# Recommender tower with a compressed interaction network: tile 0 ahead of the weight folds, a fifth table picked by matmul, a PSUM copy in another bank, and diagonals moved to ScalarE

**Trace summary.** One profiled execution on the slowest core, in us unless ns is written; L12 is line 12 of the kernel. 1 busy time (PEld: TensorE's weight loads), 2 busy tenths in 40 slices (PEclk: granted clock), 3 DMA queues, 4 the chain that ended last, 5 costly groups with the idle time before them and its releaser, 6 DMA issues.

```text
span 284.8 us, 5819 instructions
## 1 busy us (share of the span) xinstructions
PE 248.3 (87%) x2341; PEld 237.2 (83%) x2341; DVE 213.3 (75%) x463; ACT 137.5 (48%) x343; POOL 180.5 (63%) x183
## 2 busy tenths in 40 slices
PE   7799500499884999999999999999999999989896
PEld 7666300499784999999999999999999999989795
DVE  7747999999919997996999696999499859930000
ACT  2577600037900665277256717653772577147403
POOL 4787778788777777777777777777777772000000
PEclk9999955559996999999999999999999999999899
DMA  8834000000376102001110210120011011000100
GB/s 234 260 90 69 13 15 7 14 12 9 54 97 106 39 12 39 14 14 27 24 17 15 37 16 12 16 39 12 16 23 29 12 16 29 5 2 0 21 4 0
DMA packets 17786, 10.46 MB, mean 37 GB/s; under 512 B 6804, under 2 KB 17232, under 8 KB 17632
## 3 DMA queue, kind: packets, MB, share of 16 engines
q1 hardware_dynamic: 11088, 7.14, 9.2%
q0 software_dynamic: 5632, 2.89, 8.8%
q10 hardware_dynamic: 1040, 0.07, 0.3%
HBM read 9.41 MB, written 0.68 MB: 35 GB/s over the span
## 4 chain that ended last, share of the span: by engine, by line
PE 76%; DVE 10%; POOL 6%; ACT 3%; DMA 3%; issue 2%; DVEq 0%
PE ring L564 36%; PE z_bank L582 20%; POOL rows_e L298 6%; PE h_bank L605 5%; DVE pairs L432 4%; PE hot_p L549 3%; PE ring L593 3%; PE ring L595 3%; PE ring L597 3%; DVE cin L306 2%; PE h_bank L612 2%; DMA rows_e<-in_tbl_dram,ids_all 1%; DVE block_e L309 1%; ACT cubic_w L648 1%; DMA ids_all<-in_ids_dram 1%
## 5 line engine op out<-in xcount | busy, mean ns | idle before, releaser
L298 POOL DMA_INDIRECT rows_e<-in_tbl_dram,ids_all x176 | 179.7, 1021 | 56.0 <-issue 53.0
L564 PE MATMUL ring<-block_e,pairs 128*80 128x44 f32 (+1 forms) x1024 | 103.0, 270 | 26.5 <-DVE block_e L309 26.5
L564 PEld LDWEIGHTS ring<-block_e,pairs 128*80 128x80 f32 (+1 forms) x1024 | 102.1, 181 | 28.1 <-issue 28.1
L432 DVE TENSOR_TENSOR pairs<-emb_p,emb_t 128x512 f32<-128x512 f32 (+2 forms) x80 | 90.6, 1165 | 0.8
L582 PE MATMUL z_bank<-early,cubic_w 128*128 128x128 f32 x496 | 58.9, 281 | 2.6 <-ACT early L691 1.3
L582 PEld LDWEIGHTS z_bank<-early,cubic_w 128*128 128x128 f32 x496 | 57.6, 197 | 3.0 <-ACT cubic_w L648 1.5
L681 ACT ACTIVATE early<-ring 128x432 f32<-128x432 f32 x64 | 33.9, 530 | 47.2 <-PE ring L564 46.1
L309 DVE COPY block_e<-emb_p 32x160 f32<-32x160 f32 (+1 forms) x96 | 33.8, 352 | 2.2
L687 ACT ACTIVATE early<-ring 64x160 f32<-64x160 f32 x64 | 19.0, 296 | 20.4 <-PE ring L564 20.0
L697 ACT ACTIVATE z_sb<-z_bank,bias_z 128x128 f32<-128x128 f32 x8 | 2.9, 367 | 49.9 <-PE z_bank L586 49.9
L423 DVE STREAM_TRANSPOSE emb_t<-rows_e 128x256 f32<-128x256 f32 (+3 forms) x48 | 15.0, 350 | 14.1 <-DMA rows_e<-in_tbl_dram,ids_all 13.2
(11 more groups left out here) (78 smaller groups left out, 218.7 us busy)
## 6 DMA issues: line engine op xcount, KB each, us to landing
rows_e<-in_tbl_dram,ids_all POOLq DMA_INDIRECT x176, 2.4
early<-in_L_rec_W_dram SPq DMA_DIRECT2D x1, 1664.0 KB, 8.5
cin<-gram_rows SPq DMA_DIRECT2D x6, 250.0 KB
wt<-in_W_top_dram SPq DMA_DIRECT2D x2, 512.0 KB
gram_rows<-early SPq DMA_DIRECT2D x8, 80.0 KB, 2.1
pairs<-in_tbl_dram SPq DMA_DIRECT2D x4, 125.0 KB
pairs<-gram_rows SPq DMA_DIRECT2D x2, 250.0 KB
gram<-gram_rows SPq DMA_DIRECT2D x8, 56.0 KB
```

The costliest lines, as they stand in the source:

```text
L298: nc.gpsimd.indirect_dma_start(out=rows_e[:, k % 2, f * K:(f + 1) * K], out_offset=None, in_=tables[f], in_offset=bass.IndirectOffsetOnAxi ...
L432: nc.vector.tensor_tensor(dst, in0, in1, ALU.mult).then_inc(pairs_ready, 1)
L564: mm = nc.tensor.matmul(bank[0:rows, to:to + Q * cols], pairs[:, u, b, r0:r0 + rows], view(block_flat[u], b * Q * QS + f0, [QS, Q], [1, co ...
```

**Starting point.**

- median of 3 runs: 285.6 us (285.35 to 287.05)
- the profiled execution: time, span: 286.87 us, 284.8 us
- mean granted TensorE clock: 0.934
- PE, weight loads, DVE, ACT, POOL busy: 87%, 83%, 75%, 48%, 63%
- gathers on GpSimd: 176, mean 1021 ns, and an issue gap of about 0.3 us before each
- DVE pair products (L432): 80, 90.6 us
- DVE diagonals and copies (L309, block_e): 96, 33.8 us
- ACT diagonals (L669): 32, 648 ns each
- DVE one-hot columns (L409): 48, 482 ns each
- PE pick of table rows (L549), in the chain: 3% of the span
- PE waits for DVE's diagonals: 26.5 us in two waits, the longest 21.4 us

**Reference program.**

```
e  = stack([tbl_f[ids[:, f]] for f in 26], axis=1)            # (1024, 26, 32)
x1 = einsum('bik,bjk,hij->bhk', e, e, W1) + b1                # H = 128
x2 = einsum('bik,bjk,hij->bhk', x1, e, W2) + b2
z  = concat([x1, x2], axis=1).sum(-1)                         # (1024, 256)
h  = relu(concat([z, dense_ctx]) @ W_top1 + b_top1)           # 272 -> 512
h  = relu(h @ W_top2 + b_top2)                                # 512 -> 256
y  = h @ W_top3                                               # 256 -> 1
```

**Change tried.** Seven things are changed together. VectorE makes both parts of tile 0, both halves, before it folds weights. Its order within a tile is AU transposes, AU products of half 0, sums of the picked parts, T transposes, T products of half 0, then the same products for half 1. The second PSUM copy of the transposed T rows goes to the bank of the picked rows (t_p) and not to emb_p. A fifth table is picked by one-hot columns (field 18), so each tile gathers 21 fields. ScalarE writes the AU diagonals of both halves and the T diagonal of half 0, twelve instructions a tile for four; it also zeroes half of block_e at the start and issues the DMAs of the ids. The one-hot columns of tile 1 are made right after those of tile 0, later ones after the tile before. The folds run on the T fields and the cross terms first, and TensorE transposes the folded weights in that order, with a wait for each part. Tile 7 follows the same order on TensorE as tiles 1 to 6: layer 1 and 2 of tile 6 stand between and behind the halves of its moments.

```diff
-    RUNS = [(17, 1), (21, 3)]
-    PICKED = [f + 2 * i for f, n in RUNS for i in range(n)]
+    RUNS = [(17, 2, 1), (21, 3, 2)]
+    PICKED = [f + step * i for f, n, step in RUNS for i in range(n)]
...
-        hot_first = odd[0:XP, hot_first_at:hot_first_at + NX * CH * P // 2].bitcast(BF16)
+        hot_first = [odd[0:XP, at:at + NX * CH * P // 2].bitcast(BF16) for at in (hot_first_at, 0)]
...
         emb_p = ps("emb_p")
...
+        odd_zeroed = sem("odd_zeroed")
...
-            if k == 0:
-                return F_M0 + h * HALF
-            first = F_T1 + (k - 1) * PER_TILE
-            return first + C1 + h * HALF if k == TILES - 1 else first + h * (HALF + C1)
+            return F_M0 + h * HALF if k == 0 else F_T1 + (k - 1) * PER_TILE + h * (HALF + C1)
 
         def layer1_fill(k):
-            return F_T1 + k * PER_TILE + (HALF if k < TILES - 2 else 0)
+            return F_T1 + k * PER_TILE + (HALF if k < TILES - 1 else 0)
 
...
         EMB_AU, EMB = 5, 8
-        MADE_AU, MADE_H0, MADE = 14, 20, 26
+        MADE_AU, MADE_T = 5, 2
+        MADE_H0, MADE = MADE_AU + MADE_T, 2 * (MADE_AU + MADE_T) + Q
+        DIAG = 3 * Q
         N_INIT = Q + 1
         N_CONSTS = 1 + len(RUNS)
         N_W1, N_GW = 21, 3
-        N_FOLD1, N_FOLD2 = 35, 31
-        WARM_UP = (8, 14)
+        N_FOLD1, N_FOLD2, N_FOLD_T, N_FOLD_CROSS = 35, 31, 7, 8
+        WARM_UP = (8, 14, 14)
         N_SPLIT, N_RUNS = 5, len(RUNS)
 
         def rotations(n, d):
...
             sp.dma_start(bias_in[:, 0:1], b1.rearrange("(h a) -> h a", a=1)).then_inc(b_in, 16)
             sp.dma_start(bias_in[:, 1:2], b2.rearrange("(h a) -> h a", a=1)).then_inc(b_in, 16)
+            for x, f in enumerate(PICKED):
+                sp.dma_start(raw[:, x * CH * K:(x + 1) * CH * K],
+                             tables[f].rearrange("(p c) k -> p (c k)", c=CH)).then_inc(raw_in, 16)
+            sp.dma_start(w2_raw, w2.rearrange("h i l -> h (i l)")).then_inc(w2_in, 16)
             sp.dma_start(wt1[:, 0:2, :], w_top1[0:2 * P, :].rearrange("(c p) n -> p c n", p=P)).then_inc(mlp_in, 16)
 
             sp.wait_ge(padded, 2)
...
-                        x += n
-                    dve.wait_ge(row_ready, 1)
-                    copy(row_f[:], row_i[:], consts)
-            dve.wait_ge(zeroed, UNITS)
-            blocks = block_e[:].rearrange("p u b q f -> p (u b q f)")
-            for q in range(Q):
-                nc.vector.memset(view(blocks[q * K:(q + 1) * K], q * QS, [Q * QS, UNITS * UB], [QS - 1, 2]),
-                                 1.0).then_inc(init_ready, 1)
-            all_pairs = pairs[:].rearrange("p u b r -> p (u b r)")
-            def ones_row(tile):
-                at = tile * 2 * UB * RS + R_ONE
-                nc.vector.memset(view(all_pairs, at, [RS, 2 * UB]), 1.0).then_inc(init_ready, 1)
-            ones_row(0)
+            nc.vector.memset(block_e[:, 0], 0.0).then_inc(zeroed, 1)
+            dve.wait_ge(ids_in, 16)
+            x = 0
...
+                cells = view(cross, 0, [N_AU, GT], [GA, GA], [1, GA])
+                if term == 0:
+                    add(cells, view(cin, T0 * RW + X_AU, [RW, GT], [GA, GA], [1, GA]),
+                        view(cin, GA * RW + X_T, [1, GT], [GT, GA], [RW, GA]), signal)
+                else:
+                    add(cells, cells, view(cin, X_T + GA * GT, [1, GT], [RW, GA], [GT, GA]), signal)
             def fold(term, signal):
-                for row, n, f0, groups, l0, nl, x0, xi, xl in folds:
+                for g, (row, n, f0, groups, l0, nl, x0, xi, xl) in enumerate(folds):
+                    if g == 1:
+                        cross_cells(term, signal)
                     for d in range(term, n // 2 + 1):
                         for i, m, wrap in rotations(n, d):
                             j = i + d - wrap
@@ -375,12 +370,21 @@
                             src = view(cin, (f0 + of) * RW + x0 + with_ * xi,
                                        [GA * (RW + xi), groups], [xl, nl], [RW + xi, m])
                             add(dst, dst, src, signal)
-                cells = view(cross, 0, [N_AU, GT], [GA, GA], [1, GA])
-                if term == 0:
-                    add(cells, view(cin, T0 * RW + X_AU, [RW, GT], [GA, GA], [1, GA]),
-                        view(cin, GA * RW + X_T, [1, GT], [GT, GA], [RW, GA]), signal)
-                else:
-                    add(cells, cells, view(cin, X_T + GA * GT, [1, GT], [RW, GA], [GT, GA]), signal)
+            def ones_row(tile):
+                at = tile * 2 * UB * RS + R_ONE
+                nc.vector.memset(view(pairs[:].rearrange("p u b r -> p (u b r)"), at, [RS, 2 * UB]),
+                                 1.0).then_inc(init_ready, 1)
+            def init():
+                dve.wait_ge(zeroed, UNITS // 2)
+                dve.wait_ge(odd_zeroed, UNITS // 2)
+                blocks = block_e[:].rearrange("p u b q f -> p (u b q f)")
+                for q in range(Q):
+                    nc.vector.memset(view(blocks[q * K:(q + 1) * K], q * QS, [Q * QS, UNITS * UB], [QS - 1, 2]),
+                                     1.0).then_inc(init_ready, 1)
+                ones_row(0)
+                dve.wait_ge(init_ready, N_INIT)
 
             def part(j):
...
@@ -412,9 +419,9 @@
             def add_parts(k):
                 dve.wait_ge(hot_full, k + 1)
                 x = 0
-                for f, n in RUNS:
+                for f, n, step in RUNS:
...
 
                 if k:
                     dve.wait_ge(pairs_ready, k * MADE)
-                    dve.wait_ge(diag_ready, k * Q)
+                    dve.wait_ge(diag_ready, k * DIAG)
                 transposed(k, slots(0, GA), 0, GA)
                 transposed(k, slots(S_U, GA), GA, GA)
                 transposed(k, emb_p[:, 0:T0 * BT], 0, T0)
                 transposed(k, slots(GA, WA), 0, WA)
                 transposed(k, slots(S_U + GA, WA), GA, WA)
                 dve.wait_ge(emb_ready, k * EMB + EMB_AU)
-                for h in range(2):
-                    u = k % 2 * 2 + h
-                    if k >= 2:
-                        dve.wait_ge(ring_full, half_end(k - 2, h))
-                    for g, (row, slot) in enumerate(((R_AA, 0), (R_UU, S_U))):
-                        product(u, row, g * GA * BT + h * UB, slot * BT + h * UB, (GA, 0, 1, GA // 2), (1, 1, 1, GA))
-                    dst = view(pairs_flat[u], R_AA + GA // 2 * GA, [RS, UB], [n_pairs(GA), 2], [1, GA // 2])
-                    nc.vector.tensor_tensor(
-                        dst, view(emb_p[:], h * UB, [1, UB], [GA * BT, 2], [BT, GA // 2]),
-                        view(emb, GA // 2 * BT + h * UB, [1, UB], [S_U * BT, 2], [BT, GA // 2]),
-                        ALU.mult).then_inc(pairs_ready, 1)
-                    product(u, R1, h * UB, S_U * BT + h * UB, (GA, 1, 0, GA), (1, 0, 1, GA))
-                    copy(view(pairs_flat[u], R1 + N_AU, [RS, UB], [1, T0]),
-                         view(emb_p[:], h * UB, [1, UB], [BT, T0]), pairs_ready)
-                for q in range(Q):
-                    copy(*diagonal(emb_p, 0, k % 2 * 2 + 1, 1, q, 0, T0), pairs_ready)
-            def make_t(k):
+            def products_au(k, h):
+                u = k % 2 * 2 + h
+                if k >= 2:
+                    dve.wait_ge(ring_full, half_end(k - 2, h))
+                for g, (row, slot) in enumerate(((R_AA, 0), (R_UU, S_U))):
+                    product(emb_p[:], u, row, g * GA * BT + h * UB, slot * BT + h * UB,
+                            (GA, 0, 1, GA // 2), (1, 1, 1, GA))
+                dst = view(pairs_flat[u], R_AA + GA // 2 * GA, [RS, UB], [n_pairs(GA), 2], [1, GA // 2])
+                nc.vector.tensor_tensor(
+                    dst, view(emb_p[:], h * UB, [1, UB], [GA * BT, 2], [BT, GA // 2]),
+                    view(emb, GA // 2 * BT + h * UB, [1, UB], [S_U * BT, 2], [BT, GA // 2]),
+                    ALU.mult).then_inc(pairs_ready, 1)
+                product(emb_p[:], u, R1, h * UB, S_U * BT + h * UB, (GA, 1, 0, GA), (1, 0, 1, GA))
+                copy(view(pairs_flat[u], R1 + N_AU, [RS, UB], [1, T0]),
+                     view(emb_p[:], h * UB, [1, UB], [BT, T0]), pairs_ready)
+            def transpose_t(k):
                 dve.wait_ge(gathered[k % 2][1], (k // 2 + 1) * 16 * len(GATHERED_T))
                 dve.wait_ge(picked, (k + 1) * N_RUNS)
                 transposed(k, slots(S_T, GT), T0, GT)
+                transposed(k, t_p, T0, GT)
                 transposed(k, slots(S_T + GT, WT), T0, WT)
-                dve.wait_ge(pairs_ready, k * MADE + MADE_AU)
-                transposed(k, emb_p[:, 0:GT * BT], T0, GT)
                 dve.wait_ge(emb_ready, k * EMB + EMB)
-                for h in range(2):
-                    u = k % 2 * 2 + h
-                    product(u, R_TT, h * UB, S_T * BT + h * UB, (GT, 0, 1, GT // 2), (1, 1, 1, GT))
-                    half = GT // 2
```

(171 more changed lines are left out.)

19 lines of the change are left out of this document (4 added, 15 removed).

**Effect.** The kernel now needs 5.5% less time.

The changed kernel takes 270.07 us (median of 4 runs, 269.15 to 272.97) against 285.48 us before: 0.945 of the time, 95% interval 0.941 to 0.949, so 15.4 us less. The forecast was 267.5 us, with a range of 262 to 275.

A forecast was written before the change was run, and what follows sets the result against it. TensorE's start and the order of its first two tiles were taken to set the end, with the gathers as second limit: tile 7 at 232.5 plus 34.6 gives a span near 267, time 267.5 us, between 262 and 275.

The forecast's parts named there:

- The start of the first moments, forecast 40: Tile 0 on TensorE: first rows at 28.9, plus 6 of AU, 4 of T and 1 of one-hot work, gives 40.
- the term of 1 us for the columns: VectorE's start, before tile 0's products: the larger one-hot work was to add 1 us.
- The folds end at 61.5, tile 1 starts at 72.5: Start-up: folds end near 61.5, tile 0's sums near 72, so tile 1 starts near 72.5 and not 89.7.
- The 17 us forecast for this step: Start of tile 1 on TensorE: near 72.5 and not at 89.7, a gain of 17 us.
- The period of a tile, 26.38 by the forecast: TensorE's steady tiles from tile 1: 26.03 us each, plus 0.35 for eight more pick matmuls; six tiles lose 2 us.
- the rival that put 4 us a tile on TensorE: ScalarE's eight more diagonals delay PSUM drains in seven tiles: 28 us lost, 295 us; held unlikely, slower by over 1%: 0.02.
- The gathers as the second limit: Tile 7: seven fewer gathers bring AU rows at 222.6; about 10 us of VectorE work then hold its start until 232.5.
- The end, forecast 34.6 us from tile 7's moments: Tile 7's start to the end: 31.0 us before, plus 5.1 of tile 6's perceptron, about 1.5 of waits filled: 34.6.

**Why the prediction was right, and where it was off.**

**Main cause.** The change takes 15.4 us because VectorE and TensorE no longer wait for one another while the weights are folded. Before, VectorE folded between the two parts of tile 0, so TensorE stood idle for 21.4 us ahead of its first moments and 5.1 us ahead of those of tile 1. The folds themselves were done at 62.8 then and at 66.0 now; what held the sums of tile 0 back was TensorE's first moments, which started at 53.5, behind the first fold, and ran until 70.0, and what held tile 1 back was its pick behind those sums. Now the moments of tile 1 start at 76.75 and not at 89.67, which is 12.9 of the 17.5 us between the spans of the two profiled executions (15.4 between the medians); the end of the kernel gives 4.5, tile 1 itself at full clock 1.8, and five tiles with eight more pick matmuls take back 1.7. That the order matters is shown by single steps back: the fold put back between the parts of tile 0 costs 4.6 us; the early pick for tile 1 put back behind the sums costs 14 us, and with tile 1's one-hot columns in memory of their own 6.4 us in the run at the highest clock and 11 to 12 us in three others; the old order of the last two tiles costs 2.6 us. These costs are not meant to add up, since each is measured with all the rest of the change in place. No run puts the diagonals back on VectorE, or the second PSUM copy back in emb_p, so what these two bring is not shown. An estimate for the diagonals: the eight that moved took VectorE 1.77 and 1.37 us a tile before, so about 3 of the 12.9 us can be theirs.

**The start of the first moments, forecast 40, was 47.2.** This is the step that failed. The forecast took VectorE's first rows at 28.9, 10 us of its work for half 0 and 1 us for the larger one-hot work, and did not look at what the moved loads do. The timeline of the changed kernel there (start us, us, engine, line, operation, [idle before <-releaser]):

```profile
24.06 7.84 DVE L416 TENSOR_SCALAR pairs<-pairs,row_f 125x640 bf16<-125x640 f32 x16 [5.30 <-DMA pairs<-gram_rows]
...
33.73 0.77 DVE L430 STREAM_TRANSPOSE emb_t<-rows_e 128x256 f32<-128x256 f32 x2
...
39.75 5.36 ACT L696 ACTIVATE block_e<-emb_t 32x256 f32<-32x256 f32 x8
...
41.09 0.72 DVE L423 TENSOR_REDUCE rows_e<-hot_p 128x64 f32<-128x192 f32 x2 [1.17 <-PE hot_p L565]
...
45.13 1.95 ACT L701 ACTIVATE block_e<-emb_t 32x160 f32<-32x160 f32 x4
...
47.18 1.00 PE L580 MATMUL ring<-block_e,pairs 128*128 128x108 f32 x7 [2.93 <-ACT block_e L701]
```

The same columns in the kernel before:

```profile
23.97 3.26 DVE L409 TENSOR_SCALAR pairs<-pairs,row_f 125x512 bf16<-125x512 f32 x8 [0.75 <-DMA pairs<-gram_rows]
```

Three things came in. First, the term of 1 us for the columns was too small: the ids landed at 24.06, as before (23.97), though they were asked for 4 us earlier, and the sixteen columns of tiles 0 and 1 then took 7.84 us where the eight of tile 0 had taken 3.26, so VectorE came to the first rows at 33.7. With the perceptron's weights loaded later the ids landed at 21.0, so part of their delay is traffic. Second, the second conv weights, now behind the five tables in the queue, landed at 18.1 and not at 10.5; the matmuls that make the folded weights began at 23.7 and not at 15.2, and as the first pick stands behind them, tile 0's picked rows came at 41.1. This chain ends as late as VectorE's own: with tile 1's columns and pick both put back, VectorE was at the picked rows at 36.5 and still had to wait until 41.3, and the moments started at 47.3. Third, ScalarE, busy with the drains of the same matmuls until 39.9, wrote its twelve diagonals from 39.75 to 47.1, while VectorE had its products of half 0 ready at 44.8; TensorE waited 2.9 us for ScalarE. No run here put the load of the second weights back in its place, so their share of the delay is read from the trace and not tested.

**The folds end at 61.5, tile 1 starts at 72.5: they ended at 66.0, and it started at 76.75.** The 7 us at the first moments had shrunk to 4.3 here, because the moments are not on the path: VectorE's chain through the second half and the folds is, and it does not wait for ScalarE's diagonals. From VectorE's half 0 (forecast 40, measured 44.8) to the end of the folds it took 21.2 us, for a forecast of 21.5. The 17 us forecast for this step were 12.9.

**The period of a tile, 26.38 by the forecast, was 26.37 us.** Eight matmuls more cost 0.34 us, and ScalarE's eight extra diagonals a tile cost nothing there, which disposes of the rival that put 4 us a tile on TensorE and came to 295 us: ScalarE is 40 us busier, and TensorE shows no wait for its drains of the moments. (By the 648 ns that the rival took, eight diagonals are 5.2 us and not 4; it falls by the missing wait, whichever size is taken.) The first half of tile 1 took 5.9 us, as forecast, with the wait ahead of it gone.

**The gathers as the second limit.** I had the AU rows of tile 7 at 222.6 and its moments held until 232.5. The rows came at 222.3 and VectorE's products of half 0 were ready at 232.1, but TensorE came only at 234.85, late by its own start. So the gathers did not bind, by 2.8 us; ScalarE's last diagonals, ready at 233.0, were closer, by 1.9 us. With a 22nd gather a tile the gathers do bind: the kernel with four picked tables took 275.3 and 277.9 us (and over 282 in two runs at a lower clock, one of which was traced), and in the trace the rows of tile 7 came at 234.0 and TensorE waited 3.0 us for that tile. The fifth table is no gain by itself; it keeps the gathers out of the way of the rest.

**The end, forecast 34.6 us from tile 7's moments, took 32.45.** I had kept the sums of the last tile at the 8.8 us of the trace of before, at a mean clock of 0.81; they took 6.9 at full clock. With the old order of the last two tiles put back they took 7.2, so the slow sums came from that run's clock, as far as one trace each can say.

The last two errors, 2.35 us too early at tile 7 and 2.15 too long behind it, cancel; the span of 267.3 us is the forecast 267 partly by luck. The median lies 2.8 us above the profiled run's span, where I had added 0.5; 1.9 of it is what this execution's own time has above its span, which was 2.1 before.

**What to carry to other kernels.**

When two engines work through a start-up in turn, order each one's work by what the other needs next, and place one-off work (here the weight folds) where nobody waits for it. Then check that whatever the new order frees (a gather queue, a buffer shared with a later tile) does not become the next wait by a few microseconds: here the products that hang on the gathers were ready 2.8 us ahead of TensorE, ScalarE's diagonals 1.9 us, and a buffer that tile 1's pairs share with its one-hot columns added 5.5 us to the price of a late pick. A transfer moved forward in a queue pushes others back; follow the chain of the one that was pushed.

**What the runs showed of the hardware.**

The price of a short wait of TensorE is not fixed. Ahead of tile 1's moments, waits of 3.95, 4.2 and 10.1 us were each followed by 64 matmuls at a mean granted clock of 0.54 to 0.56, next to the lower level of 1.2 GHz, and they took 10.5 to 10.8 us where 5.9 us is the time at 2.4 GHz; before the change 5.1 us of waiting was followed by 8.0 us at 0.74. Ahead of tile 0's moments nearly the same wait of 2.9 us was followed by 12.0, 13.6 and 15.2 us for the same 128 matmuls in three kernels that do the same up to there (the old order of the last two tiles, the late pick, and the changed kernel), and by 16.4 us in the kernel with the perceptron's weights loaded later. The trace of the kernel with columns and pick put back shows a 12.0 and a 10.7:

```profile
47.30:59.30 12.00, 11.98 (x128) 11.88 (x128) 11.88 (x42) 7.87 (x20) 9.87 (x8) 1.00 0.07 12
...
83.90:94.60 10.70, 10.70 (x66) 10.70 (x66) 10.57 (x19) 3.33 (x8) 8.26 (x9) 0.55 0.53 100
```

(granted clock in the third column from the end) and that of the kernel with the perceptron's weights later has 0.72 where the first of these lines has 1.00:

```profile
46.10:62.50 16.40, 16.37 (x132) 16.40 (x133) 16.24 (x63) 7.87 (x20) 13.65 (x10) 0.72 0.05 10
```

The Trainium skill, page "TensorE: Matmul & The Clock Gate", Part 1, says that the slow stretch at the start of a kernel varies from run to run of one kernel; these traces show the like behind a wait in the middle. It puts the cost of that first ramp under 1% of a typical span; here the slow half behind one later wait cost 4.8 us, 1.7% of the span of 279.2 us in that trace, and the measurement decides for this kernel.

The ids for the columns, two transfers of 312.5 KB onto 125 partitions, landed 9.4 us after their issue at 14.7 in the changed kernel, and 7.2 us after it with 1.05 MB of other loads held back. The Trainium skill, page "DMA: Bandwidth & Descriptors", section "Why a DMA increments its semaphore by 16 and not by 1", states that a transfer is carried by the largest number of engines, up to 16, that divides the outermost size of both its sides. By that rule it would be 5 for 125 partitions, an estimate; no run here shows the split.
